# Adjacency aggregation as three split passes on TensorE, with the splitting on ScalarE and GpSimd

**Trace summary.** How to read it: one execution, slowest core, us unless ns; L and a number is a source line. 1 busy time by engine, 2 the same in 40 slices (tenths; PEclk the granted TensorE clock), 3 DMA queues, 4 the chain that set the end, 5 groups by cost and what they waited for, 6 DMA issues and landing times.

```text
span 833.0 us, 15661 instructions
## 1 busy us (share of the span) xinstructions
PE 790.9 (95%) x4673; PEld 637.9 (77%) x4673; DVE 643.6 (77%) x1869; ACT 480.6 (58%) x935; POOL 406.4 (49%) x451
## 2 busy tenths in 40 slices
PE   9899999999999999999999989678899999999995
PEld 7688788879879878878878878668777676766662
DVE  5768768867867867867867875799699999579896
ACT  1354444444444445444544544499899998378873
POOL 0354444444444444444444443101877777159996
PEclk9999999999999999999999999856999999999998
DMA  7021131132022022022032000290133234144422
GB/s 254 26 76 55 49 101 57 44 101 70 31 101 71 30 101 84 17 101 79 22 101 94 6 26 26 84 384 6 34 102 101 88 111 126 61 121 143 143 81 63
DMA packets 50865, 70.18 MB, mean 84 GB/s; under 512 B 3793, under 2 KB 22033, under 8 KB 50705
## 3 DMA queue, kind: packets, MB, share of 16 engines
q1 hardware_dynamic: 50400, 69.65, 25.7%
q10 hardware_dynamic: 432, 0.15, 0.1%
HBM read 52.98 MB, written 16.81 MB: 84 GB/s over the span
## 4 chain that ended last, share of the span: by engine, by line
PE 69%; DVE 11%; ACT 8%; issue 7%; POOL 3%; DMA 1%; DVEq 0%; POOLq 0%; SPq 0%; ACTq 0%
PE bank L1513 19%; PE bank L1517 10%; PE bank L1518 9%; PE bank L1519 9%; PE wide L1513 7%; PE bank L1740 3%; ACT zT L900 2%; ACT AT L900 2%; PE bank L1753 2%; PE bank L1523 2%; PE wide L1753 1%; PE wide L1519 1%; PE wide L1517 1%; PE wide L1518 1%; DVE F_ L1147 1%
## 5 line engine op out<-in xcount | busy, mean ns | idle before, releaser
L1517 PE MATMUL bank<-c_hi,conv_hi 128*128 128x256 f32 x416 | 123.2, 296 | 1.2 <-POOL c_lo L674 1.2
L1518 PE MATMUL bank<-c_lo,conv_hi 128*128 128x256 f32 x416 | 117.4, 282 | 0.0
L680 POOL TENSOR_TENSOR AT_lo<-AT,AT_hi 128x512 fp32r<-128x512 f32 x64 | 82.0, 1305 | 72.5 <-ACT AT_hi L804 72.5
L1519 PE MATMUL bank<-c_hi,conv_lo 128*128 128x256 f32 x416 | 117.2, 282 | 0.0
L1517 PEld LDWEIGHTS bank<-c_hi,conv_hi 128*128 128x128 f32 x416 | 78.8, 189 | 8.3 <-issue 7.3
L1518 PEld LDWEIGHTS bank<-c_lo,conv_hi 128*128 128x128 f32 x416 | 78.7, 189 | 0.7
L1519 PEld LDWEIGHTS bank<-c_hi,conv_lo 128*128 128x128 f32 x416 | 78.7, 189 | 0.0
L728 POOL TENSOR_SCALAR zT<-AT,c,d 128x512 f32<-128x512 f32 x64 | 56.6, 889 | 29.4 <-PE bank L1740 19.0
L1212 DVE SCALAR_TENSOR_TENSOR nT<-trT,ghT 128x512 f32<-128x512 f32 x16 | 11.1, 692 | 71.2 <-ACT trT L859 71.2
L719 POOL TENSOR_TENSOR AT<-AT,hidT 128x512 f32<-128x512 f32 x32 | 40.8, 1275 | 49.2 <-ACT hidT L892 49.2
L663 POOL TENSOR_TENSOR x_lo<-x1T,x_hi 128x512 fp32r<-128x512 f32 x16 | 22.0, 1377 | 78.8 <-ACT x1T L800 78.8
(11 more groups left out here) (313 smaller groups left out, 2324.2 us busy)
## 6 DMA issues: line engine op xcount, KB each, us to landing
adj<-adj_t SPq DMA_DIRECT2D x23, 1024.0 KB, 7.0
xk<-x_tok SPq DMA_DIRECT2D x16, 256.0 KB, 2.9
xT<-x_fm SPq DMA_DIRECT2D x16, 256.0 KB, 3.1
x_dram<-c1w SPq DMA_DIRECT2D x16, 256.0 KB, 2.0
wh_dram<-whk SPq DMA_DIRECT2D x16, 256.0 KB, 2.1
ebc<-ei_dram SPq DMA_DIRECT2D x16, 256.0 KB, 3.3
whk<-wh_dram SPq DMA_DIRECT2D x16, 256.0 KB, 2.6
hp_dram<-nT SPq DMA_DIRECT2D x16, 256.0 KB, 2.1
```

The source lines that it names most:

```text
L680: pool.tensor_tensor(ATp[1][:, c, :], AT[:, c, :], ATp[0][:, c, :].bitcast(F32), ALU.subtract).then_inc(s_al, 1)
L1517: pe.matmul(out_, w[0], x[0], start=start, stop=False)
L1518: pe.matmul(out_, w[0], x[1], start=False, stop=False)
L1519: return pe.matmul(out_, w[1], x[0], start=False, stop=stop)
```

**Timings so far.**

- time, median of 3 runs: 835.37 us (834.35 to 836.63)
- profiled execution, its own time: 834.77 us
- profiled execution, span: 833.0 us
- TensorE (PE) busy: 790.9 us, 95%
- VectorE (DVE) busy: 643.6 us, 77%
- ScalarE (ACT) busy: 480.6 us, 58%
- GpSimd (POOL) busy: 406.4 us, 49%
- TensorE in the chain that ended last: 69%
- mean granted TensorE clock: 0.971 of full speed

**Reference program.**

```python
def _L0_gnn_ref(x, adj, eps, W1, b1, W2, b2):
    aggregated = jnp.einsum('bnm,bmd->bnd', adj, x)      # adj (16, 512, 512), x (16, 512, 128), float32
    h = (1.0 + eps) * x + aggregated
    h = jax.nn.relu(h @ W1 + b1)
    return h @ W2 + b2
...
    # layer 1: convolutions (1 and 17 taps), messages weighted by exp(-dist) * adj, a GRU cell
    # layer 2: attention with batch norms over all 16 graphs, masked by adj
    # layer 3: attention of another form, masked by adj
x = _layernorm(x + L0(x, adj)); x = _layernorm(x + L1(x, adj)); x = _layernorm(x + L2(x, adj)); x = _layernorm(x + L3(x, adj))
```

**Change tried.** From the fifth batch on the aggregation runs as `mm3` (twelve passes in place of four matmuls). ScalarE makes the rounded parts of adjacency and rows two batches ahead, GpSimd the remainders, in this order: two quarters of the adjacency, the rows, the third quarter, the remainder of x1 for the next iteration, the last quarter. The four new tiles take room in the slots: ten instead of eight are loaded again, in two parts with a semaphore each. The adjacency is loaded one batch earlier. The batch loop keeps five rounds of two batches; three iterations on either side are written out.

```diff
-        WSLOTS = 8
+            adjp = pair("adj", [P, C, N])
+            xkp = pair("xk", [P, C, D])
+        WSLOTS = 10
+        EARLY = 5
+        PLAIN = 4
...
 def iterations(eng, iteration):
-            iteration(0, 0, True, False)
-            with eng.Fori(0, (B - 2) // 2) as i:
-                iteration(i * 2 + 1, 1, False, False)
-                iteration(i * 2 + 2, 0, False, False)
-            iteration(B - 1, 1, False, True)
+            for t in range(PLAIN - 1):
+                iteration(t, t % 2, t == 0, False)
+            with eng.Fori(0, (B - PLAIN - 2) // 2) as i:
+                iteration(i * 2 + PLAIN - 1, 1, False, False)
+                iteration(i * 2 + PLAIN, 0, False, False)
+            for t in range(B - 3, B):
+                iteration(t, t % 2, False, t == B - 1)
+
+        def splits_ahead(t):
+            return not (isinstance(t, int) and not PLAIN <= t + 2 < B)
...
 # SyncE
-                if not first:
-                    if not last:
-                        sp.wait_ge(s_adj, 16 * t)
-                        load_adj(t + 1)
+                if isinstance(t, int) and 1 <= t < PLAIN - 1:
+                    sp.wait_ge(s_adj, 16 * t)
+                    load_adj(t + 1)
+                if splits_ahead(t):
+                    sp.wait_ge(s_adj, 16 * (t + 1))
+                    load_adj(t + 2)
+                if not first:
                     store_x2(t - 1)
                     store_wh(t - 1)
...
-            with sp.Fori(0, WSLOTS) as i:
-                sp.dma_start(adj[:, i], adj_t[i].rearrange("(c p) i -> p c i", p=P)).then_inc(s_adj2, 16)
+            for lo, hi, s in ((0, EARLY, s_adj2), (EARLY, WSLOTS, s_adj3)):
+                with sp.Fori(lo, hi) as i:
+                    sp.dma_start(adj[:, i], adj_t[i].rearrange("(c p) i -> p c i", p=P)).then_inc(s, 16)
...
 # GpSimd
+            def adj_low(b, c0_, c1):
+                for c in range(c0_, c1):
+                    pool.wait_ge(s_adh, C * (b - PLAIN) + c + 1)
+                    pool.tensor_tensor(adjp[1][:, c, :], adj[:, adj_slot(b), c, :], adjp[0][:, c, :].bitcast(F32),
+                                       ALU.subtract).then_inc(s_adl, 1)
+
+            def xk_low(b):
+                pool.wait_ge(s_xkh, b - PLAIN + 1)
+                pool.tensor_tensor(xkp[1][:], xk[:], xkp[0][:].bitcast(F32), ALU.subtract).then_inc(s_xkl, 1)
...
                 AT_low(t)
                 if not last:
                     root(1, t + 1, na)
+                if splits_ahead(t):
+                    adj_low(t + 2, 0, 2)
+                    xk_low(t + 2)
+                    adj_low(t + 2, 2, C - 1)
+                if not last:
                     x1_low(t + 1, 1 - p)
+                if splits_ahead(t):
+                    adj_low(t + 2, C - 1, C)
...
 # ScalarE
+            def adj_high(b):
+                act.wait_ge(s_agg, b)
+                act.wait_ge(s_adj, 16 * b)
+                for c in range(C):
+                    act.copy(adjp[0][:, c, :], adj[:, adj_slot(b), c, :]).then_inc(s_adh, 1)
+
+            def xk_high(b):
+                act.wait_ge(s_x, 16 * (b + 1))
+                act.copy(xkp[0][:], xk[:]).then_inc(s_xkh, 1)
...
                     x2_t(t - 1)
+                if splits_ahead(t):
+                    adj_high(t + 2)
                 act.wait_ge(s_cvx, 2 * (t + 1))
...
                 act.copy(xnp_[0][:], bank[2][:]).then_inc(s_xn, 1)
+                if splits_ahead(t):
+                    xk_high(t + 2)
                 if not last:
                     x1_t(t + 1, 1 - p, not first)
...
 # VectorE, layer 2
-            dve.wait_ge(s_adj2, 16 * WSLOTS)
+            dve.wait_ge(s_adj2, 16 * EARLY)
...
-            with dve.Fori(2, B - 1) as t:
+            with dve.Fori(2, EARLY) as t:
+                third(t, False, False, False)
+            dve.wait_ge(s_adj3, 16 * (WSLOTS - EARLY))
+            with dve.Fori(EARLY, B - 1) as t:
                 third(t, False, False, False)
...
 # TensorE, aggregate(b)
                 pe.wait_ge(s_x, 16 * (b + 1))
+                if not (isinstance(b, int) and b < PLAIN):
+                    pe.wait_ge(s_xkl, b - PLAIN + 1)
+                    for c in range(C):
+                        pe.wait_ge(s_adl, C * (b - PLAIN) + c + 1)
+                        ins = mm3(bank[4][:], [x[:, c, :] for x in xkp], [a[:, c, :] for a in adjp], c == 0, c == C - 1)
+                    ins.then_inc(s_agg, 1)
+                    return
                 for c in range(C):
```

More of the change, by code:

```diff
@@ L293, in build @@
         s_mh = sem("s_mh")
+        s_adh = sem("s_adh")
+        s_adl = sem("s_adl")
+        s_xkh = sem("s_xkh")
+        s_xkl = sem("s_xkl")
+        s_adj3 = sem("s_adj3")
         s_adj2 = sem("s_adj2")
@@ L490, in raw @@
             first = at < 12 * D
-            slot = B - 3 if first else B - 2
+            slot = WSLOTS if first else B - 2
             at = at if first else at - 12 * D
```

**Outcome.** The edit cost 0.98% of the run time.

The changed kernel takes 843.34 us (median of 4 runs, 842.27 to 844.57) beside 834.89 us for the kernel before on the same chip: a ratio of 1.0098, 95% interval 1.0079 to 1.0116. The profiled execution took 842.31 us with a span of 840.5 us.

A forecast was written before the change was run, and what follows sets the result against it. The chain from the first gate's tanh through the GRU to F's transposes was taken to bound each batch, not TensorE's own time. Saving on the path about nothing plus hidden added work gave 835.4 us, 8 in 10 between 831.5 and 839.0.

The forecast's parts named there:

- a shorter aggregation is worth nothing on the path: Batch loop, first two layers: aggregation lies beside the 8.17 us chain from first gate's tanh to F's transposes; saving about nothing.
- The saving itself: Aggregation on TensorE: twelve split passes take 2.72 us instead of 3.43, saving 0.71 us a batch, 8.5 us over twelve.
- all of it would become wait for F: TensorE behind the aggregation: its wait for F grows from 0.27 to about 1.0 us, and the transposes start unchanged.
- the added work is hidden, because both engines have idle time: Five ScalarE copies and five GpSimd subtractions a batch, the latter 1.29 us each, fit idle time and cost nothing.
- The term taken as zero: Cost in the batch loop of the added ScalarE copies and GpSimd subtractions, expected to be hidden.
- slower would come from a late low part of x1 and a stalled convolution: First convolution: x1's low part slips past its spare time, each batch loses 0.4 us, 840 us; slower by over 0.3% 0.22.

**Why the prediction was wrong.**

The prediction was no change, 835.4 us within 831.5 to 839.0. The measured time is 843.3.

**The main cause.** GpSimd's added subtraction of the last adjacency quarter falls on the moment at which VectorE starts the GRU's first operation, and whichever of the two starts second is held until the other has ended. Where GpSimd was first, by 0.02 to 0.2 us, that operation took 1.6 to 1.8 us in place of 0.69, on the chain that sets each batch's length: in five batches behind this subtraction and in a sixth behind the low part of x1, which came later by the other added subtractions. With the last quarter's subtraction left out the kernel took 837.3 us, so it is worth 6.0 of the 8.5 us.

**That a shorter aggregation is worth nothing on the path: right.** With the three passes kept and the splitting taken away, the kernel took 834.9 us beside 834.8 before; with the splitting kept and plain passes, 844.1. The chain from the first gate's tanh to F (the tile whose transposes the distances come from) runs beside the aggregation. The saving itself, forecast at 0.71 us a batch, measured 0.65 (3.43 less 2.78). That all of it would become wait for F was too simple: with the splitting taken away that wait grew from 0.27 to 0.41 us a batch (4.9 us over 12), and 0.32 us (4.2 over 13, where the kernel before had 1.2 in all) is spent on the convolution's low parts.

**That the added work is hidden, because both engines have idle time: the step that failed.** Five more subtractions a batch fit into GpSimd's time, but not beside VectorE's. The term taken as zero measured 8.5 us: 6.0 for the last quarter, and 2.5 that stay without it. For these the trace of the kernel without it shows two early batches at 9.0 to 9.1 us instead of 8.1 from tanh to F, and some 0.08 us a batch from F to the tanh: x1's normalization, four operations, takes 2.84 us instead of 1.11 beside the first two quarters, and the low part of xc, next on VectorE, comes later by it. No run left ScalarE's added copies out alone.

**That slower would come from a late low part of x1 and a stalled convolution: the wrong mechanism.** The low part of x1 was ready ahead of the first convolution in the loop (in one batch at 307.45, for passes that began at 308.56); TensorE's waits there do not have it. Lateness was judged by when an operation ends, and the harm was done by when it starts.

**What the profile before already showed.** Two rows of its timeline show GpSimd's addition of a bias to the rows and a VectorE subtraction with two SBUF inputs, of the shape that takes 0.69 us elsewhere (the low part of xc):

```profile
346.40 1.51 POOL L658 TENSOR_TENSOR xk<-xk,row 128x512 f32<-128x512 f32 x1
...
346.80 1.67 DVE L1046 TENSOR_TENSOR h_lo<-c1w,h_hi 128x512 fp32r<-128x512 f32 x1
```

The second took 1.67 us and ended 0.56 us after GpSimd did (346.40 + 1.51 = 347.91, 346.80 + 1.67 = 348.47), as the held GRU operation did later. The same operation of an early batch (37.83), with nothing on GpSimd beside it, took 0.69 us; from 67.7 us on it took 1.66 or 1.67 in all fourteen batches, behind the same addition. The Trainium skill, on the page "SBUF — State Buffer" under "Who interferes with whom", says that a VectorE instruction with two inputs in SBUF contends with a GpSimd instruction that reads SBUF, and that the one that comes second is blocked fully. The traces agree: 1.81 us when VectorE was second, 1.76 for GpSimd's 1.27 to 1.29 when it was, and 0.69 unchanged for the GRU operation that reads PSUM and one SBUF tile.

**What to carry to other kernels.**

Before work is put into an engine's idle time, ask not only whether it fits there but what runs on the other engine at that moment; a pair of equal operations with different times in the old trace, the longer one ending just after a GpSimd operation, is the sign. Work that is moved next to a chain that sets the period must be placed by when it starts: here a few hundredths of a us decided over some 1.1 us a batch. And take a saving at its worth on the chain: the split passes were 0.65 us a batch shorter and, alone, worth nothing.

**What the hardware showed beyond expectation.**

GpSimd subtractions that follow each other at once let about one VectorE operation through apiece. With three in a row beside x1's normalization, and the rows' subtraction close behind, its four operations, 0.34 us each alone, took 4.86 us, and the kernel with that order went to 858.6 us. These operations read one full tile in SBUF and two columns of scalars, so it is not only operations on two full tiles that are held. That order's executions also lie further apart: 855.5 to 863.6 us and one at 871.5, where those of the kernel before, on the same chip, lie between 834.1 and 837.0. That such meetings make the time uncertain is not shown; in the longest execution, the only one with a trace, TensorE's lower clock in four batches accounts for about 6 us.
